# Mixer: the small exponentials ahead of the first tile's clamps, the row features ahead of its last decays, and another order of work at the mixer's end

**Trace summary.** The page is one execution under the profiler, slowest core; times in us unless marked ns, Lnnn a source line. Parts: engine busy times, 40 slices in busy tenths (PEclk is TensorE's granted clock), DMA queues, the critical chain, the costliest instruction groups (busy, mean ns, idle before and its releaser), DMA issues. The chain is left out here.

```text
span 1525.8 us, 22698 instructions
## 1 busy us (share of the span) xinstructions
PE 1478.2 (97%) x8434; PEld 1268.3 (83%) x8434; DVE 1035.0 (68%) x1750; ACT 784.4 (51%) x1343; POOL 784.2 (51%) x480
## 2 busy tenths in 40 slices
PE   6999999999999999999999999999999999999999
PEld 5878999998877687788788779778779999999877
DVE  7573665666456798788869869867735566666455
ACT  3313666666522467566556656644125666666311
POOL 3103777777355345645643754652026777776342
PEclk9999999999999999998999999999999999999999
DMA  8032777877544120020011011013315788776253
GB/s 308 28 121 79 258 267 258 282 270 240 188 167 137 43 84 1 29 69 29 14 56 56 1 56 43 20 62 144 106 39 191 263 283 283 272 253 240 69 172 123
DMA packets 70717, 213.78 MB, mean 140 GB/s; under 512 B 8080, under 2 KB 8080, under 8 KB 69712
## 3 DMA queue, kind: packets, MB, share of 16 engines
q1 hardware_dynamic: 48528, 154.66, 29.0%
q0 software_dynamic: 11360, 37.23, 8.2%
q10 hardware_dynamic: 10720, 20.45, 3.7%
HBM read 179.28 MB, written 33.03 MB: 139 GB/s over the span
## 5 line engine op out<-in xcount | busy, mean ns | idle before, releaser
L609 POOL TENSOR_TENSOR g_lo<-g_raw,g_hi 128x1408 fp32r<-128x1408 f32 x54 | 178.9, 3314 | 122.9 <-ACT g_hi L772 120.5
L609 POOL TENSOR_TENSOR u_lo<-u_raw,u_hi 128x1408 fp32r<-128x1408 f32 x54 | 174.3, 3228 | 61.5 <-ACT u_hi L772 61.5
L1801 PE MATMUL bank<-u_hi,xgT 128*128 128x352 f32 x624 | 168.5, 333 | 0.0
L1801 PE MATMUL bank<-g_hi,xgT 128*128 128x352 f32 x624 | 163.4, 324 | 0.0
L1824 PE MATMUL bank<-d_hi,hT 128*128 128x512 f32 (+1 forms) x468 | 159.5, 395 | 3.6 <-DVE hT L1113 3.6
L639 POOL DMA_INDIRECT xg<-token_x,row_of x78 | 86.8, 1112 | 137.1 <-DVE row_of L1258 120.5
L821 ACT ACTIVATE gate<-bank 128x512 f32<-128x512 f32 (+1 forms) x48 | 28.6, 596 | 215.5 <-PE bank L1754 215.5
L693 POOL TENSOR_TENSOR w_hl<-w_raw,w_hl 128x1024 fp32r<-128x1024 f32 x35 | 88.3, 2523 | 95.3 <-ACT w_hl L772 95.3
L1769 PE MATMUL bank<-d_hi,hT 128*128 128x512 f32 (+1 forms) x384 | 127.8, 405 | 4.6 <-DVE hT L1113 4.0
L1275 DVE TENSOR_TENSOR d_lo<-d_raw,d_hi 128x1024 fp32r<-128x1024 f32 x54 | 106.1, 1964 | 28.7 <-ACT d_hi L772 28.7
L1754 PE MATMUL bank<-xs,g_hi 128*128 128x512 f32 (+1 forms) x384 | 120.3, 397 | 4.1 <-DVE X L1449 1.7
(11 more groups left out here) (262 smaller groups left out, 3688.4 us busy)
## 6 DMA issues: line engine op xcount, KB each, us to landing
g_raw<-in_w_gate SPq DMA_DIRECT2D x54, 704.0 KB, 5.9
u_raw<-in_w_up SPq DMA_DIRECT2D x54, 704.0 KB, 6.6
d_raw<-in_w_down SPq DMA_DIRECT2D x54, 512.0 KB, 4.9
w_raw<-in_w_in SPq DMA_DIRECT2D x36, 512.0 KB, 3.5
routed_y<-ys ACTq DMA_DIRECT2D x32, 512.0 KB, 4.5
d_raw<-in_w_down SPq DMA_DIRECT2D x54, 192.0 KB, 5.1
token_x<-xn SPq DMA_DIRECT2D x8, 1024.0 KB, 6.2
X<-in_x SPq DMA_DIRECT2D x4, 1024.0 KB, 9.7
```

What stands on the lines that cost most here:

```text
L609: pool.tensor_tensor(half_of(piece, 1, s), raw_at[piece][s % RING][:], half_of(piece, 0, s).bitcast(F), ALU.subtract)\
L1801: ins = pe.matmul(dst[:, 0:FE], xgT[:, n % 2, hx, kc], half_of(piece, hw, NS + j)[:, kc], start=(m == 0), stop=(m == 3 * KD - 1))
```

**Old kernel.**

| what | value |
|---|---|
| median of three runs | 1526.17 us (1524.55 to 1528.92) |
| profiled execution: time, span | 1527.5 us, 1525.8 us |
| TensorE matmul (PE) busy | 1478.2 us, 97% |
| VectorE (DVE) busy | 1035.0 us, 68% |
| ScalarE (ACT) busy | 784.4 us, 51% |
| GpSimd (POOL) busy | 784.2 us, 51% |
| granted TensorE clock, mean | 0.988 |

**Computes.**

```python
x = x + 0.5 * ffn(layernorm(x), ...)      # 8 routed experts, top 2, and a shared one
x = x + mixer(layernorm(x), ...)
x = x + 0.5 * ffn(layernorm(x), ...)

def mixer(u):
    z, xBC, dt = split(u @ W_in.T)
    x, Bm, Cm = split(silu(conv(xBC) + conv_b))
    dt_s = softplus(dt + dt_bias)
    # scan over tokens, for each head:
    state = exp(dt_s * A) * state + dt_s * outer(x, Bm)
    y = Cm @ state + D * x
    yg = y * silu(z)
    yn = yg * rsqrt(mean(yg * yg) + 1e-5) * norm_w
    return yn @ W_out.T

def ffn(x):                               # the shared part; the routed one is alike
    return silu(x @ W_gate) * (x @ W_up) @ W_down
```

**Change tried.** In ScalarE's stream, the first tile's first two clamps, which stood after the last convolution's SiLU, now stand after the three small exponentials `wd`, `dec` and `ecs`; these stand where they were, behind the copy of `GB`, and now wait for the sums themselves. In TensorE's stream, the transposes of the next rows' features (line 2105) stand ahead of the first tile's `decays` 2 and 3, and behind them in the other tiles as before. At the mixer's end, ScalarE takes the squares of the last tile ahead of the high half of the up weights; GpSimd makes the low half of the gate weights, then the reciprocal root, then the low half of the up weights; and TensorE waits for the residual only ahead of the first up product of the last layer, not ahead of its first gate product.

```diff
@@ -601,10 +601,10 @@
                                pattern=[[1, P]], channel_multiplier=-1).then_inc(s_ready, 1)
             pool.wait_ge(s_ready, READY)
 
-            def weights_of(g0, s):
-
-
-                for piece in range(2):
+            def weights_of(g0, s, pieces=range(2)):
+
+
+                for piece in pieces:
                     pool.wait_ge(f_whi[piece], g0 + s + 1)
                     pool.tensor_tensor(half_of(piece, 1, s), raw_at[piece][s % RING][:],
                                        half_of(piece, 0, s).bitcast(F), ALU.subtract)\
@@ -754,8 +754,9 @@
 
                 for i in range(BATCH):
                     turn(i)
-                weights_of(nf * SETS, 0)
+                weights_of(nf * SETS, 0, (0,))
                 turn_rms(BATCH - 1, TPB - 1)
+                weights_of(nf * SETS, 0, (1,))
 
             for k, what in enumerate(PLAN):
                 (ffn if what == "ffn" else mixer)(k)
@@ -1034,9 +1035,6 @@
                                     z_out(j, u, half)
                                     if u == 7:
                                         conv_out(j * NCH + NCH - 2 + half, NCH - 2 + half)
-                                    if (u, half) == (7, 1):
-                                        clamp(j * TB, 0)
-                                        clamp(j * TB, 1)
                         for q in range(TB):
                             n = j * TB + q
                             if q >= 1:
@@ -1055,9 +1053,12 @@
                                 split_hi(xb[:, 0, :, q * P:(q + 1) * P], bank[3][:].rearrange("p (c t) -> p c t", c=KD), l_hi)
 
                             if q == 0:
+                                after(m_sums, j + 1, BPB)
                                 act.activation(wd[:], d_p[:], ACT.Exp)
                                 act.activation(dec[:], tot, ACT.Exp)
                                 act.activation(ecs[:], pcs, ACT.Exp).then_inc(m_dec, 1)
+                                clamp(n, 0)
+                                clamp(n, 1)
                             decay(n, 0)
                             decay(n, 1)
                             if q == 0:
@@ -1077,8 +1078,8 @@
                         after(m_E, 2 * TPB, 2 * TPB)
                         weights_of(nf, 0, 0)
                         y_hi(TPB - 1)
+                        squares(TPB - 1)
                         weights_of(nf, 1, 0)
-                        squares(TPB - 1)
 
                 act.wait_ge(m_wdt, 16)
                 split_hi(wdt[:, 0], wdt_raw[:], m_wdt_hi)
@@ -1679,8 +1680,6 @@
             def ffn(k):
                 nf, nm = phase_counts(k)
                 g0, j0 = nf * SETS, nf * JOBS
-                wait_residual(pe, k)
-
                 def transpose(bk, src, signal):
                     for c in range(KD):
                         ins = pe.transpose(bank[bk][:, c * P:(c + 1) * P], src[:, c * P:(c + 1) * P], ident[:])
@@ -1749,6 +1748,8 @@
                         terms.sort(key=lambda term: term[1])
                     for part, dst in enumerate((bank[par], bank[2 + par])):
                         for n, (kc, hw, hx) in enumerate(terms):
+                            if first and part == 1 and n == 0:
+                                wait_residual(pe, k)
                             if first and n == 2 * KD:
                                 pe.wait_ge(f_wlo[part], g0 + s + 1)
                             ins = pe.matmul(dst[0:fw, 0:width], half_of(part, hw, s)[:, kc, f0:f0 + fw], x_of(hx, kc),
@@ -2097,14 +2098,21 @@
                                 products(n)
                             if q >= 1:
                                 y_features(n - 1)
+                            def next_features():
+
+                                pe.wait_ge(l_xn, i * TPB + (n + TB + 1))
+                                after(m_Bt, n + 1, TPB)
+                                for c in range(KD):
+                                    ins = pe.transpose(bank[3][:, c * P:(c + 1) * P], xn_m[:, q % 2, c * P:(c + 1) * P],
+                                                       ident[:])
+                                ins.then_inc(l_tp, 1)
+
+                            if q == 0:
+                                next_features()
                             decays(n, q, 2)
                             decays(n, q, 3)
-                            pe.wait_ge(l_xn, i * TPB + (n + TB + 1))
-                            after(m_Bt, n + 1, TPB)
-                            for c in range(KD):
-                                ins = pe.transpose(bank[3][:, c * P:(c + 1) * P], xn_m[:, q % 2, c * P:(c + 1) * P],
-                                                   ident[:])
-                            ins.then_inc(l_tp, 1)
+                            if q:
+                                next_features()
                             if q >= 1:
                                 project(n - 1, range(2) if n < TPB - 1 else (0,))
 
```

**Estimate beforehand.** The prediction took TensorE (97% busy) to bound the kernel, so only its idle moments could be won. Its terms, 1.7 + 0.6 + 2.0 = 4.3 us, gave 1521.9 us, with a range of 1519.2 to 1525.2 us.

**After the run.** The edit hardly moved the run time (-0.33%).

The kernel with the change took 1523.17 us (median of 20 runs, 1518.83 to 1533.6), the kernel before beside it 1529.19 us (20 runs). The ratio is 0.9967, with a 95% interval of 0.9955 to 0.998: about 5.0 us faster. The profiled execution took 1525.9 us, its span is 1524.1 us.

What follows compares the result with a forecast made beforehand.

Steps and rivals of the forecast that it cites:

- The two blocks in which TensorE waited 1.93 us for the old state's part: First tiles: VectorE's two products meet less of GpSimd's work and end about 1 us sooner; 2.0 us for two blocks.
- The two blocks that begin a sequence: First tiles: TensorE's 1.6 us wait for xw goes, one for the last large exponential comes; 0.3 us each, 0.6 us.
- The end of the mixer: Last layer's first gate product: TensorE's 1.73 us wait for the residual goes, nothing behind takes it back; 1.7 us.
- The earlier transposes of the row features: First tiles: they fill the time in which TensorE would wait for the moved clamps; they add nothing.

**Why the prediction was right in its time and wrong in its parts.**

The forecast was 1521.9 us, 4.3 us below the 1526.17 us measured ahead of it, with a range of 1519.2 to 1525.2 us. The measured time was 1523.17 us, beside 1529.19 us for the kernel before in the same set of runs: 5.0 us by the ratio 0.9967. The main cause of the measured gain is that the 1.9 us waits of TensorE in the first tiles of the second and the fourth block are gone, and that such a wait had a price behind it too, in TensorE's clock: some 2.5 us of idle time in the two blocks, and, by an estimate, up to 2.6 us by a higher granted clock over the whole kernel. With the first tiles alone changed the kernel took 1528.0 us beside 1530.54 us (ratio 0.9979); with the mixer's end alone, 1528.53 us (ratio 0.9994). What shows that the wait has a price in the clock is a kernel that is the old one in everything, but has TensorE repeat two state products in that wait: it does 3.4 us more of TensorE work, took 1525.83 us beside 1529.66 us (ratio 0.9978), and its mean granted clock rose from 0.9854 to 0.9904.

- *The two blocks in which TensorE waited 1.93 us for the old state's part were to gain 1.0 us each, since GpSimd would be done sooner and VectorE's products meet less of it.* The mechanism is right and its size nearly so. In the fourth block xw started 1.5 us sooner, the two products 0.6 us later, and they ended 1.3 us sooner, all counted from the block's first `decays`. The two products went from 4.21 us to 2.36 us and TensorE's wait from 1.93 to 0.29 us. Without a half-clock stretch the second block takes 125.86 us with the wait filled and 124.64 us with the change: 1.2 us.
- *What was left out: the clock.* In all three profiles with the old first tiles and the wait unfilled, TensorE's granted clock was at its lower level (1.2 instead of 2.4 GHz) for 6.8 or 10.2 us in both blocks, beginning 0.2 to 2.4 us behind the end of this wait. The second block then took 126.67 to 128.30 us, 0.8 to 2.4 us more than the 125.86 us it takes with the wait filled. With the new first tiles it has a stretch of 3.4 us at most, behind its first tile. Over 32 runs of the change the mean granted clock is 0.9879, over 58 of the kernel before 0.9857; at 1.16 us for each 0.001, the slope over all runs, that is 2.6 us. The rise goes with the first tiles: 24 runs of two kernels that change only them (with and without the earlier row features) have 0.9881, 24 runs of two that change only the mixer's end, or only its wait, 0.9856, and 35 runs of the kernel before beside them 0.9859. Where in the kernel the time at half clock is saved is not shown. The profiled executions of the full change have as much of it as the one before, or more (37.5 and 41.0 us, before 37.5 us), since new stretches stand in the blocks that begin a sequence and in the projection at the mixer's end, whose 24 matmuls take 7.33 and 7.69 us in place of 5.72 us.
- *The two blocks that begin a sequence were to gain 0.3 us each: TensorE waits less for xw and more for the last large exponential.* They lost 0.3 to 0.4 us each (122.84 and 122.90 us with the new first tiles, 122.52 us before, in the third block); in the first profile of the change, with stretches at half clock of 3.4 and 6.8 us, they lost 1.3 and 1.4 us. The step that failed is taking the end of TensorE's products in the tile for the end of the tile. TensorE is 0.6 us ahead there, but the next thing it needs is y, which VectorE adds up behind the last masked product and GpSimd then gates. Timeline of the third block before, and in the second profile of the change:

```profile
834.59 0.69 DVE L1586 TENSOR_TENSOR L<-L,GB 128x512 f32<-128x512 f32 x1 [1.00 <-ACT L L987]
...
837.00 1.27 DVE L1644 TENSOR_TENSOR y<-y,bank 128x512 f32<-128x512 f32 x2
837.21 0.61 PE L1998 MATMUL bank<-cs_rows,head_row 96*128 96x128 bf16 x8
...
837.82 2.69 POOL L752 TENSOR_TENSOR y<-y,zs 128x512 f32<-128x512 f32 x2 [6.18 <-DVE y L1644]
```

```profile
835.28 0.69 DVE L1587 TENSOR_TENSOR L<-L,GB 128x512 f32<-128x512 f32 x1 [1.00 <-ACT L L988]
...
836.97 0.61 PE L1999 MATMUL bank<-cs_rows,head_row 96*128 96x128 bf16 x8
...
837.69 1.27 DVE L1645 TENSOR_TENSOR y<-y,bank 128x512 f32<-128x512 f32 x2
...
838.50 2.69 POOL L752 TENSOR_TENSOR y<-y,zs 128x512 f32<-128x512 f32 x2 [8.23 <-DVE y L1645]
```

  The block's first `decays` stand at 821.37 and 821.74 us. From there TensorE's next tile starts 15.84 us on before and 15.23 us on after, 0.6 us sooner; but VectorE's last masked product starts at 13.22 and 13.54 us, and the sum of y at 15.63 and 15.95 us, 0.3 us later. That is the delay of the large exponentials behind the moved clamps. The prediction had seen it, at 0.4 to 0.7 us, but set it only against the wait for xw, not against y.
- *The end of the mixer was to give its whole wait of 1.73 us, as nothing behind it would take it back.* The wait did go, and with only the end changed the gate product starts 1.9 us sooner after the last transposes of y began. But the ratio is then 0.9994 (0.9975 to 1.0012), and in the profile 0.7 us was left at the first down product: a stretch of 3.4 us at half clock begins 6.4 us behind the gate product's start, where the router's small products end, and covers the transposes of xn and the first up products. All four profiles in which the residual's wait is moved have one there, one of the four with the old end has (that of the first tiles changed without the earlier row features). That the new end brings it about is likely, not shown. The wait was also smaller to begin with: with the new first tiles and the old end it is 0.84 us. With the residual wait alone moved, the kernel took 1528.73 us beside 1530.54 us (ratio 1.0002, 0.9984 to 1.002), and in its profile 0.62 us came back as a wait for xn; so the root between the two low halves seems to be needed too.
- *The earlier transposes of the row features were to add nothing.* The profiles agree: with them put back behind the decays, three of the mixer's four parts are as long to within 0.05 us, the fourth differs with its stretches at half clock, and the ratio is 0.9982 (0.9966 to 0.9998), as against 0.9979 (0.9959 to 0.9999) with the features ahead. What is open is a difference of 2.0 us at equal granted clock, in favour of the features ahead.

So two terms were too large (the end, by 0.6 to 1 us; the blocks that begin a sequence, by 1.3 us together, with the wrong sign), and what was missing, the clock, made up for them. That the total came out near the forecast is in part luck. So is the nearness of the bare time: the kernel before measured 1529.19 us in 20 runs, 3.0 us above the 1526.17 us from which the forecast was counted. The Trainium skill, page "TensorE: Matmul & The Clock Gate", Part 1, says that a clock gate lets four or eight of eight pulses through, by how busy TensorE has been of late. The trace agrees: its record of the clock has only the levels 0.5 and 1.0. By that rule a wait can have a price behind it beyond its own length, and the filled waits agree, at 3.4 us for two of 1.9 us.

**What to carry to other kernels.**

The length of a wait is not its price, in either direction. Here two waits of 1.9 us were worth 3.4 us when they were only filled and none of their time was taken out, one of 1.73 us gave back about 1 us, and the two for xw gave nothing. Look at the granted clock in the windows behind a wait, before and after, and at the means of many runs, since the stretches at half clock move. Where a wait can't be removed, fill it with repeated products and time that; it helps to separate the clock's share from the idle time's. And when work is pulled forward on one engine, follow what is pushed back to the last consumer of the tile, which here was not the engine's own next product but the sum of y two engines on.

**What the runs showed of the hardware.**

More work on TensorE made the kernel faster: 8 more matmul instructions, 3.4 us of work, and 3.4 us less time. In the window around the second block's first tile the mean granted clock went from 0.84 to 1.00.

VectorE's product of 128x512 by a mask takes 0.69 us where GpSimd is idle beside it (third block above), and 0.67 us where GpSimd's sum over 128x1024 starts 0.16 us behind it. It takes 2.60 us where it starts while that sum (2.72 us) is running, and then ends 0.55 us after the sum. So it seems to stand until GpSimd is done, rather than to run slowly. The two products of 4.21 us in the kernel before also ended 0.55 us after GpSimd's update of the state. Timeline of the fourth block's first tile, second profile of the change, then of the kernel before:

```profile
957.06 0.67 DVE L1587 TENSOR_TENSOR L<-L,GB 128x512 f32<-128x512 f32 x1
957.22 2.72 POOL L747 TENSOR_TENSOR y<-y,xD 128x1024 f32<-128x1024 f32 x1 [2.43 <-DVE y L1599]
957.89 2.60 DVE L1587 TENSOR_TENSOR L<-L,GB 128x512 f32<-128x512 f32 x1 [0.16 <-ACT L L988]
```

```profile
952.31 4.21 DVE L1586 TENSOR_TENSOR L<-L,GB 128x512 f32<-128x512 f32 x2 [0.74 <-ACT L L987]
...
953.62 2.35 POOL L723 TENSOR_TENSOR S<-S,dec 128x1024 f32<-128x1024 f32 x1
```

The Trainium skill, page "GPSIMD Engine Reference", section 1, says that GpSimd shares its interfaces to SBUF with VectorE and that instructions of VectorE with two inputs in SBUF meet it there. The rows agree. GpSimd is the less hurt of the two: its product for xw took 1.90 us before and 1.91 us after, with quite different neighbours. It is not spared, though: its update of the state took 2.35 us beside those products, where its median is 1.90 us.
